# Scores of the last attention stage as four 32-row products over a ring of PSUM bank pairs

## The diff under test

The spread k has two heads instead of four, and the scores of an item are four products of 32 rows and 256 columns, each into the first half of a bank of its own. An item thus has two pairs of banks, out of a ring of three pairs (banks 0 to 5); heads 0 to 3 lie in its first pair, heads 4 to 7 in its second. The turned probabilities have no banks of their own any more: they overwrite the item's second pair. On TensorE both groups of four turns stand together at the start of a step and wait for all eight exponentials; then come the output projection, the projections of the new item, the scores, the turn of the inverse sums and the product with v. The order on ScalarE stays. The early start of the stage (`EARLY`, `AFTER`), which was set to do nothing, is removed.

```diff
+        pair3 = sb("pair3", [128, 2])
-        km3 = part(flat_b, 0, 3, H3 // 2, T)
+        km3 = part(flat_b, 0, 3, 2, T)
-        def score_bank(i):
-            return 0 if i <= EARLY - 3 else 2 * ((i - EARLY + 3) % 2)
+        def first_pair(i):
+            return 2 * i % 3
+        def second_pair(i):
+            return (2 * i + 1) % 3
+        def score_at(i, h):
+            pair = first_pair(i) if h < 4 else second_pair(i)
+            return 2 * pair + h // 2 % 2, 128 * (h % 2)
...
# GpSimd
+            pool.wait_ge(s["half_ready"], 1)
+            pool.tensor_tensor(pair3[:, :], half3[:, 0:2], half3[:, 2:4], ALU.add).then_inc(s["half_ready"], 1)
...
-                        pool.wait_ge(s["d_s_ps"], 2 * (i - 2))
+                        pool.wait_ge(s["d_s_ps"], 4 * (i - 2))
                     pool.tensor_tensor(km3[:, i % 3, :, :],
-                                       qk[:, b, 1, :].unsqueeze(1).to_broadcast([E, H3 // 2, T]),
-                                       half3[:, :].unsqueeze(2).to_broadcast([E, H3 // 2, T]),
+                                       qk[:, b, 1, :].unsqueeze(1).to_broadcast([E, 2, T]),
+                                       pair3[:, :].unsqueeze(2).to_broadcast([E, 2, T]),
                                        ALU.mult).then_inc(s["d_km"], 1)
...
# TensorE
                 def turn(i, k):
-                    pe.wait_ge(s["d_exp"], 8 * i + 4 * k + 4)
-                    if i >= 1:
-                        pe.wait_ge(s["d_pT_act" if k else "d_pT_dve"], i)
+                    pe.wait_ge(s["d_exp"], 8 * i + 8)
                     for h in range(4):
-                        last = pe.transpose(ps[:, 4 + k, 128 * h:128 * h + 128], p3[:, i % 2, 4 * k + h, :],
-                                            ident[:, :])
+                        last = pe.transpose(ps[:, 2 * second_pair(i) + k, 128 * h:128 * h + 128],
+                                            p3[:, i % 2, 4 * k + h, :], ident[:, :])
                     last.then_inc(s["d_pT_ps"], 1)
-                def scores(i, bank, before):
+                def scores(i):
                     c, b = ITEMS[i]
                     pe.wait_ge(s["d_km"], i + 1)
-                    if before >= 0:
-                        pe.wait_ge(s["d_exp"], 8 * before + 8)
-                    if bank:
+                    if i >= 1:
+                        pe.wait_ge(s["d_exp"], 8 * (i - 1) + 4)
+                    if i >= 2:
+                        pe.wait_ge(s["d_pT_dve"], i - 1)
+                        pe.wait_ge(s["d_pT_act"], i - 1)
+                    else:
                         pe.wait_ge(s["n_xnT"], NB)
-                    for k in range(2):
-                        pe.matmul(ps[:, bank + k, :], qk[64 * k:64 * k + 64, b, 0, :],
-                                  km3[64 * k:64 * k + 64, i % 3, :, :],
+                    for j in range(4):
+                        bank, _ = score_at(i, 2 * j)
+                        pe.matmul(ps[:, bank, 0:256], qk[32 * j:32 * j + 32, b, 0, :],
+                                  km3[32 * j:32 * j + 32, i % 3, :, :],
                                   start=True, stop=True).then_inc(s["d_s_ps"], 1)
                 back = at(4)
...
                 if back is not None:
                     turn(back, 0)
+                    turn(back, 1)
...
+                if (i := at(5)) is not None:
+                    ... (wres, wait d_ctxn, wo3: moved here from behind the projections)
                 if (i := at(0)) is not None:
...
-                if (i := at(5)) is not None:
-                    ...
-                if back is not None:
-                    turn(back, 1)
+                if (i := at(2)) is not None:
+                    scores(i)
                 if back is not None:
                     pe.wait_ge(s["d_rrow"], back + 1)
...
                     pe.transpose(ps[:, 7, 128:256], rrow[:, back % 2, :], ident[:, :]).then_inc(s["d_r_ps"], 1)
...
-                if (i := at(2)) is not None and not (early and step < EARLY):
-                    scores(i, score_bank(i), i - 1 if i < EARLY - 2 else i - 2)
                 if back is not None:
...
# ScalarE
                     for h in range(4):
-                        act.activation(p3[:, i % 2, 4 * k + h, :],
-                                       ps[:, score_bank(i) + k, 128 * h:128 * h + 128], ACT.Exp,
+                        bank, col = score_at(i, 4 * k + h)
+                        act.activation(p3[:, i % 2, 4 * k + h, :], ps[:, bank, col:col + 128], ACT.Exp,
...
-                    act.activation(p3T[:, 4:8, :], ps[:, 5, :], ACT.Copy).then_inc(s["d_pT_act"], 1)
+                    act.activation(p3T[:, 4:8, :], ps[:, 2 * second_pair(i) + 1, :], ACT.Copy).then_inc(s["d_pT_act"], 1)
...
# VectorE
-                    dve.tensor_copy(p3T[:, 0:4, :].rearrange("p h t -> p (h t)"), ps[:, 4, :]).then_inc(s["d_pT_dve"], 1)
+                    dve.tensor_copy(p3T[:, 0:4, :].rearrange("p h t -> p (h t)"),
+                                    ps[:, 2 * second_pair(back), :]).then_inc(s["d_pT_dve"], 1)
...
+                    for k, pair in enumerate((first_pair(i), second_pair(i))):
+                        dve.wait_ge(s["d_s_ps"], 4 * i + 2 * k + 2)
+                        dve.tensor_reduce(nmax3[:, i % 2, 4 * k:4 * k + 4].rearrange("p (j h) -> p j h", h=2),
+                                          ps[:, 2 * pair:2 * pair + 2, 0:256].rearrange("p j (h k) -> p j h k", k=T),
+                                          AX_X, ALU.max, negate=True).then_inc(s["d_max"], 1)
```

More of the change, by code:

```diff
@@ L248, in xattn_ffn_kernel @@
         NLAG = 3
-        AFTER = {}
-        EARLY = 0
         def turn_slots(n):
@@ L462, in _ @@
             each_batch(attn0, 2, {NB: lambda: rstd_b(0)})
-            pool.wait_ge(s["half_ready"], 1)
+            pool.wait_ge(s["half_ready"], 2)
             for t in range(STEPS):
                 experts_attn1(t)
-                if t in AFTER:
-                    over_items(nodes, *AFTER[t])
-            over_items(nodes, EARLY, NI + 8)
+            over_items(nodes, 0, NI + 8)
         @block.tensor
@@ L753, in nodes @@
                         pe.wait_ge(s["d_node"], at(6) + 1)
+                if (i := at(5)) is not None:
+                    c, b = ITEMS[i]
+                    (sq, _, _), _ = node_sources(c)
+                    pe.wait_ge(s["f_wres"], 1)
+                    pe.matmul(ps[:, 6, 384:512], wres[:, c, :], nodesT[:, sq, b, :], start=True, stop=False)
+                    pe.wait_ge(s["d_ctxn"], i + 1)
+                    pe.matmul(ps[:, 6, 384:512], wo3[:, c, :], ctxn[:, i % 2, :], start=False,
+                              stop=True).then_inc(s["d_o_ps"], 1)
                 if (i := at(0)) is not None:
@@ L1312, in nodes @@
                 back = at(4)
[L1313 to L1324, removed]
                 if back is not None:
@@ L1355, in nodes @@
                     dve.tensor_scalar(veps_a[:, b:b + 1], mv_a[:, b, 1:2], 1e-6, None, ALU.add).then_inc(s["e_veps"], 1)
-                if (i := at(2)) is not None and not (early and step < EARLY):
-                    maxima(i)
+                if (i := at(2)) is not None:
+                    for k, pair in enumerate((first_pair(i), second_pair(i))):
[3 more added lines that the diff above has]
+                                          AX_X, ALU.max, negate=True).then_inc(s["d_max"], 1)
                 if (b := to_finish(at, 7)) is not None:
```

## The computation

```python
nodes = {-1: inputs}
for c in range(6):
    nsrc = min(c + 1, 5)
    snode = c - nsrc
    ...
    q = ew[c, 0] * (nodes[c - 1] @ We[eq] + be[eq])
    k = ew[c, 1] * (nodes[snode] @ We[ek] + be[ek])
    v = ew[c, 2] * (nodes[snode + nsrc // 2] @ We[ev] + be[ev])
    o = mha(q, k, v, Wq[c], Wk[c], Wv[c], Wo[c])     # 8 heads of 16 columns
    nodes[c] = act_w[c] * o + q
    ...
x = x + layernorm(nodes[5])

def mha(...):
    scores = einsum("bqhd,bkhd->bhqk", qh, kh) / sqrt(16)
    attn = softmax(scores, axis=-1)
    return einsum("bhqk,bkhd->bqhd", attn, vh).reshape(B, S, d) @ wo
```

## Where the time went without the edit

| | before |
|---|---|
| median of three runs | 451.09 us |
| the profiled execution's own time | 451.06 us |
| its span in the profile | 449.3 us |
| TensorE matmuls (PE) busy | 379.7 us, 85% |
| VectorE (DVE) busy | 328.0 us, 73% |
| ScalarE (ACT) busy | 294.5 us, 66% |
| GpSimd (POOL) busy | 213.3 us, 47% |
| mean granted TensorE clock | 0.921 of full speed |

### Its profile

How to read it: one execution, slowest core, us unless ns; L and a number is a source line. 1 busy time by engine, 2 the same in 40 slices (tenths; PEclk the granted TensorE clock), 3 DMA queues, 4 the chain that set the end, 5 groups by cost and what they waited for, 6 DMA issues and landing times.

```text
span 449.3 us, 10266 instructions
## 1 busy us (share of the span) xinstructions
PE 379.7 (85%) x3220; PEld 280.6 (62%) x3220; DVE 328.0 (73%) x1021; ACT 294.5 (66%) x1281; POOL 213.3 (47%) x223
## 2 busy tenths in 40 slices
PE   3459697978998879999436999999999999999972
PEld 1225363647887768888324676666777776666651
DVE  4767887985556887777642677777778777777875
ACT  3058785876235345555111699999999999999881
POOL 7947959620026667777642333333333333333323
PEclk9598796999899999999655799999999999999997
DMA  8905455300000000000000000000000000000001
GB/s 300 374 9 180 144 170 145 108 0 3 1 1 0 2 1 0 1 3 0 0 1 0 2 1 1 2 2 2 1 2 2 2 1 2 3 1 2 8 13 30
DMA packets 10901, 17.14 MB, mean 38 GB/s; under 512 B 736, under 2 KB 8032, under 8 KB 10720
## 3 DMA queue, kind: packets, MB, share of 16 engines
q1 hardware_dynamic: 10848, 16.49, 11.1%
HBM read 15.96 MB, written 0.52 MB: 37 GB/s over the span
## 4 chain that ended last, share of the span: by engine, by line
PE 42%; DVE 3%; issue 2%; POOL 2%; ACT 1%; DVEq 0%; POOLq 0%; ACTq 0%
PE ps L737 11%; PE ps L724 10%; PE ps L799 6%; PE ps L761 3%; PE ps L771 3%; PE ps L763 3%; PE ps L762 3%; PE ps L769 2%; PE ps L781 1%; POOL big_c L425 1%; PE ps L661 0%; DVE nmax L1319 0%; POOL big_b L451 0%; DVE big_a L1344 0%; DVE nmr_l L1305 0%
## 5 line engine op out<-in xcount | busy, mean ns | idle before, releaser
L961 ACT ACTIVATE big_c<-ps,nmax 128x128 f32<-128x128 f32 x384 | 135.1, 395 | 8.8 <-DVE nmax L1319 8.8
L961 ACT ACTIVATION_READ_ACCUMULATOR big_c<-ps,nmax 128x1 f32 x384 | 90.8, 237 | 0.0
L1319 DVE TENSOR_REDUCE nmax<-ps 128x4 f32<-128x512 f32 x96 | 61.8, 686 | 32.5 <-PE ps L737 32.5
L451 POOL TENSOR_TENSOR big_b<-big_a,half 128x512 f32<-128x512 f32 x48 | 49.9, 1040 | 59.4 <-DVE big_a L1344 59.4
L724 PE MATMUL ps<-ident,big_c 128*128 128x128 f32 x384 | 60.3, 280 | 0.0
L849 ACT ACTIVATE big_c<-big_a,nmax 128x128 f32<-128x128 f32 x128 | 49.6, 389 | 15.8 <-DVE nmax L1037 15.4
L737 PE MATMUL ps<-big_b,big_a 64*128 64x512 f32 x192 | 55.7, 658 | 0.0
L724 PEld LDWEIGHTS ps<-ident,big_c 128*128 128x128 f32 x384 | 42.6, 141 | 10.4 <-ACT big_c L961 10.0
L521 PE MATMUL ps<-big_b,nodesT 128*128 128x512 f32 x64 | 37.0, 695 | 14.1 <-DVE big_b L1074 14.0
L444 POOL COPY rrow<-rden 128x128 f32<-128x128 f32 x48 | 13.9, 289 | 69.2 <-DVE rden L1329 69.2
L799 PEld LDWEIGHTS ps<-big_d,v 128*32 128x32 f32 x768 | 18.1, 109 | 36.6 <-issue 36.6
(11 more groups left out here) (176 smaller groups left out, 858.5 us busy)
## 6 DMA issues: line engine op xcount, KB each, us to landing
big_a<-in_fside SPq DMA_DIRECT2D x16, 512.0 KB, 4.3
wd<-in_wd SPq DMA_DIRECT2D x6, 512.0 KB, 5.7
wb<-in_wb SPq DMA_DIRECT2D x1, 2052.0 KB, 15.0
x_all<-in_x SPq DMA_DIRECT2D x1, 512.0 KB, 3.5
ctxT<-in_ctxT SPq DMA_DIRECT2D x1, 512.0 KB, 4.3
rows<-in_rows SPq DMA_DIRECT2D x1, 512.0 KB, 5.5
out<-wb SPq DMA_DIRECT2D x8, 64.0 KB, 1.6
wa<-in_wa SPq DMA_DIRECT2D x1, 320.0 KB, 4.7
```

What stands on the lines that cost most here:

```text
L451: pool.tensor_tensor(km3[:, i % 3, :, :], qk[:, b, 1, :].unsqueeze(1).to_broadcast([E, H3 // 2, T]), half3[:, :].unsqueeze(2).to_broadcast ...
L961: act.activation(p3[:, i % 2, 4 * k + h, :], ps[:, score_bank(i) + k, 128 * h:128 * h + 128], ACT.Exp, bias=nmax3[:, i % 2, 4 * k + h:4 * ...
L1319: dve.tensor_reduce(nmax3[:, i % 2, 4 * k:4 * k + 4], ps[:, score_bank(i) + k, :].rearrange("p (h k) -> p h k", k=T), AX_X, ALU.max, negat ...
```

## A guess before measuring

The prediction took a loop over TensorE and ScalarE to bound the last stage at 4.59 us a step, 0.71 more than now; over 48 items 34 us, taken as 32, giving 483 us, between 472 and 495.

## Timing with the edit

The kernel now needs 9.7% more time.

The changed kernel takes 494.12 us (median of four runs, 491.89 to 496.19) against 450.46 us before (four runs): a ratio of 1.097, 95% interval 1.090 to 1.104. It is 43.7 us slower. All of that lies in the last stage: from the first scores product to the last it takes 228.3 us (245.0 to 473.3 in the trace), before it took 184.5 us (247.2 to 431.7). Executions of one kernel differ by up to 1.7% (the kernel before took 444.8 to 452.3 us in 13 on one chip), and ratios go by fast executions alone, for that kernel the nine shortest, with a median of 448.5 us.

The account below looks back on a forecast made before the run.

Parts of the forecast that it names:

- the loop: Last stage, TensorE and ScalarE: turns, projections, scores, inverse sums, their copy and four exponentials end to end, 4.59 us a step.
- The sum of 34 us: Last stage: growth of 0.71 us a step over 48 items, taken as 32 us since some turns' time may overlap.
- the scores would fall to about half: Scores on TensorE: four side by side of 256 columns take about 0.57 us instead of 1.13 us.
- the product with v fits beside the loop: Last stage: DVE and the product with v fit beside the 4.59 us loop, with no term in its sum.
- The way to the other side: Last stage: if the loop does not bind, ScalarE's 3.55 us step, kernel about 435 us; faster by over 1%: chance 0.05.

## Looking back

### Why the prediction was right, and where its sum fell short

The main cause: the change tied a loop over TensorE and ScalarE. It put the turn of the inverse sums behind the scores. ScalarE, by the order of its program, copies those sums before it makes the next item's second four exponentials, and all eight turns of that item now wait for these exponentials. So turns, projections, scores, inverse sums and exponentials follow one another in a loop of 4.87 us, where TensorE alone had set a step of 3.88.

With the turn of the inverse sums back in its old place ahead of the scores, and all else kept, the kernel took 464.4 us instead of 494.1: 29.7 of the 43.7 us are the new place of this one 0.3 us instruction. Moved further forward than it was before the change, ahead of the three new projections, it gave 451.8 us, 42.3 us less: opening the loop gives back nearly all. With the turn in its old place the step was still 4.09 us, by the trace because the late turns and the projections stayed in the loop; no run took the late turns out as a whole. The loop might also be opened on ScalarE, with the exponentials ahead of the copy; that was not tried.

- The prediction named the loop, from the eight turns over five projections, scores, the turn of the inverse sums and their copy to four exponentials, as what binds: right. The chain of waits of the changed kernel runs through just these pieces. As the reason it gave that the turns overwrite the bank of the last exponential. That holds for the second four only; the first four need six exponentials, and let go after six they gained just 7.6 us (486.5 us).
- Its length was forecast as 4.59 us from pieces of the old trace, against 4.87. Every piece was right in kind and four were short: eight turns 0.93 us instead of 0.88, five projections up to the start of the scores 1.21 instead of 1.11, scores 0.64 instead of 0.57, turn of the inverse sums with its hand-over 0.37 instead of 0.31. Together that is 0.28 us a step, 13 us over 48 steps. About 0.1 us of it is the pause ahead of the first scores product, 0.07 us the scores themselves, which took more than half of their old time, and the rest small gaps between unlike products; pause and gaps the forecast had set to nothing.
- The sum of 34 us was then cut to 32 because turns might overlap. Nothing overlapped; that cut went the wrong way. Both make 15 us, of which 4 were luck: the sum counts 48 steps of full growth, but the last steps of the stage, long already before the change, grew less, and 43.7 us are 44 times the 0.99 us by which a step grew. So the forecast of 483 us was only 11 us low. The measured 494.1 us lay at the upper edge of the range of 472 to 495, and one of its four executions, 496.2 us, beyond it.
- That the scores would fall to about half held nearly: 1.06 to 0.64 us, start to next start. Putting the wide products back into the changed kernel gave 517.1 us, so the relief is real.
- That the product with v fits beside the loop held: it waits 0.46 us, but the wait for the exponentials behind it is longer still. But the place of the inverse sums costs also where there is no such loop: in the old banks with split turns the same move made the step 4.56 us instead of 3.88 (478.5 us), because this product then has nothing ahead of it to cover the copy.
- The way to the other side, a step bound by ScalarE at 3.55 us, appeared nowhere; with the loop opened, the step was 3.83 us.

Not foreseen was a second arm of the loop: the scores wait for ScalarE's copy out of the banks they get, and that copy stands behind four exponentials. It is 0.16 us shorter than the arm over the turns, so it did not show until the first four turns were let go earlier (486.5 us instead of the 473 expected).

### What to carry to other kernels

When instructions are put in a new order on an engine that works in order, follow each result that another engine waits for, and write out the loop from an instruction through that engine back to the same instruction: the step is at least the sum of its pieces, divided by the steps that it spans, however idle the engines are. A short instruction on which another engine's long work depends belongs as early as its inputs allow, and work that needs nothing belongs between it and whatever waits for the answer. Size such a loop by start-to-start times at the same neighbours, and look for parallel arms before promising what a cut will give.

### What the runs showed of the hardware

- Products side by side on separate rows do run together. The projections, products of 128 columns, start 0.22 us apart, so four of 256 columns one after the other would take about 1.8 us (an estimate from that spacing); on 32 rows each they hold TensorE 0.64 us to the next start. Two of 64 rows and 512 columns hold it 1.06 us, so half the columns took more than half the time (0.53). No run here separates a fixed part from the cost of having four products instead of two.
- Between a product over 128 rows and one over 32 rows there is a pause: in the changed kernel the projections start 0.22 us apart, the scores 0.32 us after the last of them (384.46 to 384.78). The Trainium skill, "TensorEngine Tiling (Array Packing)", section Key Properties, states that changing the tiling mode drains TensorE; the trace agrees with a pause of about 0.1 us, though no run here separates a drain from the start of a first product.
- A hand-over from ScalarE's last exponential to TensorE's waiting turn took 0.05 us (387.46 to 387.51), 0.05 of the 4.87 us of the loop.
